# The keys' sum, rest and third part formed on GpSimd instead of VectorE, in a two-stream transformer kernel

**Profile.** How to read it: one execution, slowest core, us unless ns; L and a number is a source line. 1 busy time by engine, 2 the same in 40 slices (tenths; PEclk the granted TensorE clock), 3 DMA queues, 4 the chain that set the end, 5 groups by cost and what they waited for, 6 DMA issues and landing times.

```text
span 3805.1 us, 72572 instructions
## 1 busy us (share of the span) xinstructions
PE 3319.7 (87%) x21293; PEld 1989.2 (52%) x21508; DVE 2606.3 (68%) x7331; ACT 1670.3 (44%) x3059; POOL 1268.6 (33%) x2337
## 2 busy tenths in 40 slices
PE   6788898889898998989989899897988979889897
PEld 4454555455554555545555455554555545555454
DVE  4676766757677576775767757777667675677764
ACT  2436344354443543445435444354443444434534
POOL 4224332343223432234322343233422334233333
PEclk8899999999999999999999999999999999999998
DMA  2110100101101011020110201101001010010110
GB/s 58 23 24 21 23 7 21 42 2 24 27 2 43 2 24 26 2 43 2 24 26 3 43 1 24 26 7 38 6 19 27 19 26 12 13 23 20 21 23 4
DMA packets 62097, 78.06 MB, mean 21 GB/s; under 512 B 8264, under 2 KB 55888, under 8 KB 60048
## 3 DMA queue, kind: packets, MB, share of 16 engines
q1 hardware_dynamic: 59760, 71.55, 8.8%
q10 hardware_dynamic: 1920, 1.57, 0.1%
HBM read 9.13 MB, written 4.19 MB: 4 GB/s over the span
## 4 chain that ended last, share of the span: by engine, by line
PE 61%; DVE 21%; issue 8%; POOL 4%; ACT 4%; DMA 1%; ACTq 1%; DVEq 1%; POOLq 0%; SPq 0%
PE bank L739 8%; PE bank L835 7%; PE bank L733 7%; DVE nmax L1401 6%; PE bank L751 6%; PE bank L821 5%; PE bank L619 5%; PE bank L629 5%; PE bank L783 3%; PE bank L577 3%; DVE stats L1156 2%; PE bank L784 2%; DVE work L1342 1%; POOL roots L1058 1%; ACT work L988 1%
## 5 line engine op out<-in xcount | busy, mean ns | idle before, releaser
L1401 DVE TENSOR_REDUCE nmax<-bank 128x1 f32<-128x512 f32 (+3 forms) x1408 | 841.5, 636 | 242.3 <-PE bank L784 228.7
L988 ACT ACTIVATE work<-bank 128x512 f32<-128x512 f32 x1280 | 727.1, 601 | 491.1 <-PE bank L821 363.1
L1124 POOL TENSOR_SCALAR_AFFINE_SELECT work<-work 128x256 f32<-128x256 f32 (+1 forms) x1280 | 468.9, 370 | 1032.5 <-ACT work L988 1018.9
L1089 POOL TENSOR_TENSOR work<-work 128x512 f32<-128x512 f32 x384 | 513.3, 1340 | 673.3 <-DVE work L1342 528.1
L821 PE MATMUL bank<-Qs,Ks 128*128 128x256 bf16 (+3 forms) x1928 | 429.6, 300 | 97.9 <-DVE nmax L1401 85.5
L1342 DVE SCALAR_TENSOR_TENSOR work<-work,bank 128x512 f32<-128x512 f32 x384 | 262.7, 684 | 320.9 <-PE bank L739 302.0
L751 PEld LDWEIGHTS bank<-w,work 128*128 128x128 f32 x3072 | 391.3, 191 | 152.4 <-issue 126.8
L783 PE MATMUL bank<-Ks,Qs 128*128 128x128 bf16 (+2 forms) x1536 | 389.5, 287 | 89.4 <-DVE nmax L1401 62.6
L733 PE MATMUL bank<-xT,w 128*128 128x512 f32 x768 | 414.6, 622 | 17.8 <-ACT work L947 14.8
L944 ACT ACTIVATE work<-bank 128x512 f32<-128x512 f32 x384 | 228.4, 595 | 448.2 <-PE bank L733 447.7
L739 PE MATMUL bank<-xT,w 128*128 128x512 f32 x768 | 405.3, 610 | 22.2 <-DVE work L1342 22.1
(11 more groups left out here) (161 smaller groups left out, 4134.6 us busy)
## 6 DMA issues: line engine op xcount, KB each, us to landing
Qs<-Qs SPq DMA_DIRECT2D x64, 288.0 KB
Qs<-q_part SPq DMA_DIRECT2D x96, 128.0 KB
Ks<-k_part SPq DMA_DIRECT2D x288, 32.0 KB
Kd<-Ks SPq DMA_DIRECT2D x32, 216.0 KB
Qs<-Qs SPq DMA_DIRECT2D x64, 96.0 KB
Xin<-in_x SPq DMA_DIRECT2D x16, 256.0 KB, 5.5
out_x<-X SPq DMA_DIRECT2D x16, 256.0 KB, 2.3
w<-in_w SPq DMA_DIRECT2D x3, 768.0 KB, 6.2
```

What stands on the lines that cost most here:

```text
L988: A(E[s][:, m % RING, :], bank[:, ring_bank(("t", (g, u)), s), :], ACT.Exp, scale=float(HD) ** -0.5).then_inc(e_ready[s].sem, 1)
L1089: G.tensor_tensor(gT[s][:, u % GR, :], upT[s][:, u % 2, :], h1T[s][:, u % 2, :], ALU.mult)\
L1124: G.affine_select(out=v, in_=v, compare_op=ALU.is_ge, fill=0.0, base=0, pattern=pat, channel_multiplier=-1).then_inc(e_masked[s].sem, 1)
L1401: V_.tensor_reduce(nmax[s][:, g % 2, heads[0]:heads[0] + c, t], src, AX_X, ALU.max, negate=True).then_inc(mx_used[s].sem, 1)
```

**Starting point.**

| What | Value |
|---|---|
| measured time, median of 3 | 3803.87 us (3802.83 to 3807.02) |
| profiled execution, its own time | 3806.99 us |
| span of the profiled execution | 3805.1 us |
| TensorE matmul, busy | 3319.7 us, 87% |
| VectorE, busy | 2606.3 us, 68% |
| ScalarE, busy | 1670.3 us, 44% |
| GpSimd, busy | 1268.6 us, 33% |
| chain that ended last, shares | TensorE 61%, VectorE 21%, issue 8%, GpSimd 4%, ScalarE 4% |

**Computes.**

```python
def _layer1_block(x, ...):            # _L1_ffn_ref, called twice
    h = _rmsnorm(x, g1)
    q, k, v = h @ wq, h @ wk, h @ wv   # 16 query heads, 4 key/value heads of 8
    q = q * cos + _rotate_half(q) * sin
    k = k * cos + _rotate_half(k) * sin
    ...                                # causal softmax attention, @ wo
    x = x + attention
    return x + _moe(_rmsnorm(x, g2))   # 4 experts, hidden 384, top 2

x = x + 0.5 * _L0_ffn_ref(_layernorm(x))      # 8 experts
x = x + _L0_attn_ref(_layernorm(x))
x = x + 0.5 * _L0_ffn_ref(_layernorm(x))
x = x + 0.5 * _L1_ffn_ref(_layernorm(x))
x = x + _L1_attn_ref(_layernorm(x))           # linear attention
x = x + 0.5 * _L1_ffn_ref(_layernorm(x))
```

**Change tried.** In `pre`, VectorE keeps the two products of the keys with cosine and sine, which read the PSUM bank. The sum of these two, the difference from the first bf16 part, and the difference that is the third part go to GpSimd, with semaphores of their own. ScalarE still forms the first and the second part. VectorE forms the first rest of the queries in the tick in which it had summed the keys. The merge weights of five stages change, and the warming matmuls: two more at the start of `heads`, once the queries' parts are stacked, and one more in `linear`.

```diff
-    ATTN0_W = [3.5, 3.82, 3, 3.4, 3.31, 0.8, 1.39, 3.31, 5.82, 5.23]
-    MOE_W = [...] + [0.8, 1.3, 0.55, 2.55] + [1.3] * 5 + [0.44, 2.16, 1.3, 1.3]
+    ATTN0_W = [3.5, 3.82, 3, 3.4, 3.31, 0.8, 1.1, 3.31, 6.11, 5.23]
+    MOE_W = [...] + [0.8, 1.3, 0.55, 2.55, 1.3, 1.3, 0.54, 2.06, 1.3, 0.44, 2.16, 1.3, 1.3]
-    PRE_W = [0.16, 4.77, 0.52, 1.71, 2.97, 0.52, 1.84, 0.75, 0.81]
+    PRE_W = [0.19, 4.77, 0.52, 1.71, 2.97, 0.52, 1.84, 0.75, 0.69]
-    HEADS_W = [19.5] + [0.78] * 11 + [1.3] * 54
-    WARM = dict(..., linear=(4, 3, 1), ..., heads=(1, 0))
+    HEADS_W = [19.5, 0.23] + [0.78] * 10 + [1.85] + [1.3] * 53
+    WARM = dict(..., linear=(5, 3, 1), ..., heads=(1, 2))
...
 # ScalarE, pre: first part of the keys (the second likewise)
-                act.wait_ge(rope_ready[s].sem, rope_ready[s].at(n, 2))
-                A(k_part[s][:, 0, :], rope_ka[s][:, :], ACT.Copy).then_inc(part0_ready[s].sem, 1)
+                act.wait_ge(k_rope_ready[s].sem, k_rope_ready[s].at(n, 1))
+                A(k_part[s][:, 0, :], rope_ka[s][:, :], ACT.Copy).then_inc(k_part0_ready[s].sem, 1)
...
 # GpSimd, pre
                 yield from front(f, s, True, True)
-                yield from idle(PRE - FRONT)
+                yield
+                wait(k_rope_mul[s], n, 1)
+                G.tensor_tensor(rope_ka[s][:, :], rope_ka[s][:, :], rope_kb[s][:, :], ALU.add)\
+                    .then_inc(k_rope_ready[s].sem, 1)
+                yield
+                wait(k_part0_ready[s], n, 1)
+                G.tensor_tensor(k_rest[s][:, :], rope_ka[s][:, :], k_part[s][:, 0, :], ALU.subtract)\
+                    .then_inc(k_rest_ready[s].sem, 1)
+                yield
+                yield
+                wait(k_part1_ready[s], n, 1)
+                G.tensor_tensor(k_part[s][:, 2, :], k_rest[s][:, :], k_part[s][:, 1, :], ALU.subtract)\
+                    .then_inc(k_part2_ready[s].sem, 1)
+                yield
+                yield
...
 # VectorE, pre, after the queries' sum
                 yield
+                yield
                 dve.wait_ge(proj_ready[s].sem, proj_ready[s].at(n, 2))
                 V_.tensor_tensor(rope_kb[s][:, :], bank[HK:2 * HK, Y0[s], :], cossink[HK:2 * HK, :], ALU.mult)
                 V_.tensor_tensor(rope_ka[s][:, :], bank[0:HK, Y0[s], :], cossink[0:HK, :], ALU.mult)\
-                    .then_inc(rope_mul[s].sem, 1)
-                dve.wait_ge(rope_mul[s].sem, rope_mul[s].at(n, 2))
-                V_.tensor_tensor(rope_ka[s][:, :], rope_ka[s][:, :], rope_kb[s][:, :], ALU.add).then_inc(...)
-                yield
-                qk = ((rope_a, q_part, q_rest), (rope_ka, k_part, k_rest))
-                for c, (rope, part, rest) in enumerate(qk):
-                    ...   # rest = rope - part 0, one tick each
-                for c, (rope, part, rest) in enumerate(qk):
-                    ...   # part 2 = rest - part 1
+                    .then_inc(k_rope_mul[s].sem, 1)
+                dve.wait_ge(part0_ready[s].sem, part0_ready[s].at(n, 1))
+                V_.tensor_tensor(q_rest[s][:, :], rope_a[s][:, :], q_part[s][:, 0, :], ALU.subtract)\
+                    .then_inc(rest_ready[s].sem, 1)
+                yield
+                yield
+                dve.wait_ge(part1_ready[s].sem, part1_ready[s].at(n, 1))
+                V_.tensor_tensor(q_part[s][:, 2, :], q_rest[s][:, :], q_part[s][:, 1, :], ALU.subtract)\
+                    .then_inc(part2_ready[s].sem, 1)
+                yield
```

More of the change, by code:

```diff
@@ L109, in macaron_kernel @@
     FFN_W = [3.5, 3.82, 3] + [1.38] * 8 + [1.49, 0.49, 2.49, 1.38, 1.38, 0.65, 1.38, 1.1, 1.38, 1.79, 3.19, 2.08]
-    ATTN0_W = [3.5, 3.82, 3, 3.4, 3.31, 0.8, 1.39, 3.31, 5.82, 5.23]
-    MOE_W = [3.96, 3.1, 3.78, 4.13, 3.24, 2.99, 0.83, 1.3, 1.77] + [1.3] * 4 + [0.47, 2.13] + [1.3] * 6 + [0.8, 1.3, 0.55, 2.55] + [1.3] * 5 + [0.44, 2.16, 1.3, 1.3]
+    ATTN0_W = [3.5, 3.82, 3, 3.4, 3.31, 0.8, 1.1, 3.31, 6.11, 5.23]
+    MOE_W = [3.96, 3.1, 3.78, 4.13, 3.24, 2.99, 0.83, 1.3, 1.77] + [1.3] * 4 + [0.47, 2.13] + [1.3] * 6 + [0.8, 1.3, 0.55, 2.55, 1.3, 1.3, 0.54, 2.06, 1.3, 0.44, 2.16, 1.3, 1.3]
     LINEAR_W = [3.5, 3.82, 2.76, 1.32, 0.73, 1.7, 2.27]
     FRONT, FFN, ATTN0, MOE, LINEAR = len(FRONT_W), len(FFN_W), len(ATTN0_W), len(MOE_W), len(LINEAR_W)
-    PRE_W = [0.16, 4.77, 0.52, 1.71, 2.97, 0.52, 1.84, 0.75, 0.81]
+    PRE_W = [0.19, 4.77, 0.52, 1.71, 2.97, 0.52, 1.84, 0.75, 0.69]
     PRE = len(PRE_W)
@@ L125, in macaron_kernel @@
     assert KV % 2 == 0
-    HEADS_W = [19.5] + [0.78] * 11 + [1.3] * 54
-    WARM = dict(ffn=(0, 4, 2), attn0=(2, 0, 0), linear=(4, 3, 1), moe=(0, 0, 0), pre=(1, 2, 0), out=(0,), heads=(1, 0))
+    HEADS_W = [19.5, 0.23] + [0.78] * 10 + [1.85] + [1.3] * 53
+    WARM = dict(ffn=(0, 4, 2), attn0=(2, 0, 0), linear=(5, 3, 1), moe=(0, 0, 0), pre=(1, 2, 0), out=(0,), heads=(1, 2))
     MX_AT = {mx_tick(g, u): (g, u) for g in range(KV) for u in range(MXU)}
@@ L370, in macaron_kernel @@
         proj_ready = rises("proj_ready", 3)
[L371 to L376, removed]
+        rope_mul = rises("rope_mul")
+        rope_ready = rises("rope_ready")
+        part0_ready = rises("part0_ready")
+        rest_ready = rises("rest_ready")
+        part1_ready = rises("part1_ready")
+        part2_ready = rises("part2_ready")
+        k_rope_mul = rises("k_rope_mul")
+        k_rope_ready = rises("k_rope_ready")
+        k_part0_ready = rises("k_part0_ready")
+        k_rest_ready = rises("k_rest_ready")
+        k_part1_ready = rises("k_part1_ready")
+        k_part2_ready = rises("k_part2_ready")
         v_ready = rises("v_ready")
@@ L524, in pre @@
                 yield
-                readies = (part0_ready, part1_ready, part2_ready)
+                q_readies = (part0_ready, part1_ready, part2_ready)
+                k_readies = (k_part0_ready, k_part1_ready, k_part2_ready)
                 def queries(a):
-                    sp.wait_ge(readies[a][s].sem, readies[a][s].at(n, 1))
+                    sp.wait_ge(q_readies[a][s].sem, q_readies[a][s].at(n, 1))
                     sp.dma_start(Qs[s][a * HD:(a + 1) * HD, :, :], q_part[s][:, a, :]).then_inc(q_stacked[s].sem, 16)
                 def keys(a):
-                    sp.wait_ge(readies[a][s].sem, readies[a][s].at(n, 2))
+                    sp.wait_ge(k_readies[a][s].sem, k_readies[a][s].at(n, 1))
                     for c in range(PART):
@@ L964, in pre @@
                 yield
-                act.wait_ge(rest_ready[s].sem, rest_ready[s].at(n, 2))
-                A(k_part[s][:, 1, :], k_rest[s][:, :], ACT.Copy).then_inc(part1_ready[s].sem, 1)
+                act.wait_ge(k_rest_ready[s].sem, k_rest_ready[s].at(n, 1))
+                A(k_part[s][:, 1, :], k_rest[s][:, :], ACT.Copy).then_inc(k_part1_ready[s].sem, 1)
                 yield
@@ L1368, in pre @@
                 V_.tensor_tensor(rope_ka[s][:, :], bank[0:HK, Y0[s], :], cossink[0:HK, :], ALU.mult)\
-                    .then_inc(rope_mul[s].sem, 1)
-                dve.wait_ge(rope_mul[s].sem, rope_mul[s].at(n, 2))
-                V_.tensor_tensor(rope_ka[s][:, :], rope_ka[s][:, :], rope_kb[s][:, :], ALU.add).then_inc(rope_ready[s].sem, 1)
+                    .then_inc(k_rope_mul[s].sem, 1)
+                dve.wait_ge(part0_ready[s].sem, part0_ready[s].at(n, 1))
+                V_.tensor_tensor(q_rest[s][:, :], rope_a[s][:, :], q_part[s][:, 0, :], ALU.subtract)\
+                    .then_inc(rest_ready[s].sem, 1)
                 yield
-                qk = ((rope_a, q_part, q_rest), (rope_ka, k_part, k_rest))
-                for c, (rope, part, rest) in enumerate(qk):
-                    dve.wait_ge(part0_ready[s].sem, part0_ready[s].at(n, c + 1))
-                    V_.tensor_tensor(rest[s][:, :], rope[s][:, :], part[s][:, 0, :], ALU.subtract).then_inc(rest_ready[s].sem, 1)
-                    yield
-                for c, (rope, part, rest) in enumerate(qk):
[L1379 to L1383, removed]
+                yield
[3 more added lines that the diff above has]
+                yield
                 dve.wait_ge(proj_ready[s].sem, proj_ready[s].at(n, 3))
```

**Outcome.** The kernel now needs 0.87% more time.

The changed kernel took 3839.17 us (median of 4 runs, 3834.95 to 3844.74) against 3805.44 us before in the same comparison: a ratio of 1.0087, with a 95% interval of 1.007 to 1.0105. That is 34 us slower, where 3790 us had been forecast.

A forecast was written before the change was run, and what follows sets the result against it. TensorE, 87% busy, was taken to bound the kernel, though waiting for VectorE where the change acts. Terms of -22 (VectorE's gain), +5 (warming) and +3 us (held GpSimd work) gave -14 us: 3790 us, range 3766 to 3816.

The forecast's parts named there:

- The gain: On VectorE, three key operations leave each of 32 projections, 65 us in all; one operation's worth counts, 0.7 us each, 22 us.
- GpSimd's cost: On GpSimd, 33% busy, the three key operations at 1.34 us each add 4.0 us per projection, 129 us in all.
- The keys' longer chain: In the projections, the keys' chain grows about 2 us, but copies issued over 4.26 us let the third part come later.
- Warming costs 5 us: In attention and linear stages, 80 added warming matmuls, 24 us if all on the path; most fall into waits, 5 us counted.
- Products and masks held behind the keys on GpSimd: On GpSimd, expert products or masks held behind the keys' work were counted as 3 us lost.
- the rival that led to 3830 us: GpSimd's new operations hold the other stream's products, 1.34 us per projection, 43 us; chance of slower by over 0.2%: 0.24.
- the sum itself: Whole kernel: gain, warming and held GpSimd work added as -22 + 5 + 3 = -14 us.

**Why the prediction was wrong.**

The forecast was 3790 us, with 3766 to 3816 as its range, and the kernel took 3839 us, 34 us more than before (ratio 1.0087, 1.007 to 1.0105). The clock does not explain it: the mean granted clock of the four runs was 0.957 to 0.963, with a median of 0.961, against 0.959 in the kernel before.

**The main cause.** Moving the keys' operations to GpSimd held up work that was not moved, in two ways. VectorE's operation at which they meet is the last one on the queries, the difference that is their third bf16 part.

- *A wait behind the slower sum.* ScalarE's in-order program kept the keys' first part ahead of the queries' second part. The first had come to depend on GpSimd's sum (1.61 us on average, 0.76 on VectorE before). ScalarE stood idle 83.2 us in all in front of it (46.9 before), and VectorE waited 44.7 us for the queries' second part, where it had not waited at all.
- *A stretch.* That wait brought VectorE's third part, which reads two SBUF tensors, into the time of two GpSimd operations in a row, and it took 1.89 us on average instead of 0.67, 39 us more over the 32. The other stream's product of the expert layer on VectorE stood behind it, and TensorE behind that: its matmuls waited 35.8 us for that product, 22.1 before.

With nothing changed but the order of these two operations on ScalarE, the kernel took 3800.9 us against 3806.6 us before (ratio 0.9986, 0.9976 to 0.9996): the whole loss is gone. With only the stretch taken away, by giving VectorE's operation one operand from PSUM (the queries' rest is left out of it), it took 3816.1 us, so the stretch cost 23 us, and TensorE's matmuls waited 18.7 us for the product. With the order of the two ScalarE operations swapped as well it took 3801.7 us, so the wait cost another 14 us. In these last two kernels TensorE's matmuls waited as long for VectorE's product (18.7 and 19.0 us), but for ScalarE's operations 51.9 us with the wait and 39.2 us without it. So by the traces the wait cost its time on ScalarE, whose program held the other stream's operations too, rather than as idle time of VectorE. This is read from the traces; no run takes away the wait of one engine and leaves that of the other.

The Trainium skill, in SBUF — State Buffer, section "SBUF: two separate sides", says that VectorE and GpSimd share a port pair as an exclusive lock, which a VectorE instruction with two SBUF inputs needs against a GpSimd instruction that reads SBUF, and that the loser waits for the whole instruction. The traces agree: in a late projection the operation with two SBUF inputs took 2.52 us and ended 0.55 us after GpSimd's second operation, and with one SBUF input it took 0.69 us at the same place.

Point by point:

- **The gain: three operations of 0.67 us leave VectorE at each projection, 65 us in all, and one of the three counts, 22 us.** The first size was too small, as the three took 75.9 us (the sum and the third part 0.76 and 0.94 us on average), and the second too large. With 52 us of this work left out of VectorE and given to nobody, the kernel took 3796.2 us, 10 us less than before (ratio 0.9976, 0.9962 to 0.9991). The 22 us had rested on an interval of 3.56 us between two units of the expert layer on TensorE, beside the keys' work on VectorE, where others took 2.69 us. But that interval holds TensorE's own projection of the values too, 0.98 us of matmuls that follow the others without a wait, and it is 3.56 us again in the changed kernel (3713.27 to 3716.83) with one key operation less on VectorE in it. An interval beside an operation was read as caused by it.
- **GpSimd's cost: about 4.0 us per projection.** It took 1.61 + 1.15 + 1.47 = 4.23 us; this term was sound in size. The Trainium skill, in GPSIMD Engine Reference, section "4.1 Engine selection", puts elementwise operations with two inputs on GpSimd at about twice VectorE's time; here the keys' rest took 1.148 us against 0.672 us, 1.7 times.
- **The keys' longer chain is hidden behind the copies of their parts.** The runs bear this out: TensorE's matmuls waited for the keys' stacked operand once, 3.0 us, in the changed kernel, and as long with the new order alone and no work moved.
- **Warming costs 5 us.** The new order and the warming matmuls alone took 3805.0 us against 3805.8 us (ratio 0.9998, 0.9986 to 1.001): no cost. The median granted clock was 0.965 in these runs, against 0.959, without a gain in time.
- **Products and masks held behind the keys on GpSimd: 3 us, and 43 us in the rival that led to 3830 us.** The rival came near the measured time for the wrong reason. GpSimd's program is the same in the kernel with ScalarE's order swapped, and so is its wait for the keys' first part (21.7 us in all, 22.8 in the changed kernel), but that kernel took 3800.9 us. So GpSimd's order cannot have held the other stream by 43 us. Whether it costs 3 us was not measured by itself.
- **The step that failed** is the sum itself: it counted what left VectorE and what GpSimd gained, and took the untouched operations as they were. Neither ScalarE's order behind the moved sum (14 us) nor the stretch of VectorE's operation beside GpSimd's (23 us) had a term; both stood at nothing. The trace before the change had a sign of the second. The 1.34 us that the forecast used for an elementwise operation on GpSimd was a mean with a median of 1.27 and a maximum of 2.14 us (first line, min/median/max in ns), and two products in a row, the first begun while VectorE ran the keys' rest, took 3.82 us together, 1.3 us more than twice the median. With the keys' operations gone from VectorE, in the changed kernel, the longest of the 384 took 1.28 us. Before the change:

```profile
L1089 POOL TENSOR_TENSOR work<-work x384: 1261/1270/2142, 212.7 to 3798.7; 128x512 f32<-128x512 f32 x192
...
3682.62 0.67 DVE L1376 TENSOR_TENSOR work<-work,k_part 32x512 f32<-32x512 f32 x1
...
3682.90 3.82 POOL L1089 TENSOR_TENSOR work<-work 128x512 f32<-128x512 f32 x2 [2.04 <-DVE work L1342]
```

What stays open is how the 34 us divide exactly. 23 and 14 us are differences of medians of kernels that each spread over 10 to 27 us; by the ratios to the kernel before they are 26 and 11 us. The median granted clock rose from 0.9605 with the PSUM operand alone to 0.964 with the wait taken away as well, and how much of the 14 us came with it is not shown. A gain from the freed VectorE lies against both costs, and its size is not shown either: the best kernel with the work moved took 3800.9 us, and the kernel with the same order and warming and no work moved 3805.0 us, with intervals that overlap (0.9976 to 0.9996 and 0.9986 to 1.001).

**What to carry to other kernels.**

When part of a chain moves to a slower engine, follow every in-order program that the chain passes through: an independent operation queued behind one that waits for the moved work inherits its delay, and here one swap on ScalarE was worth 38 us (3839.2 to 3800.9). Look at where the moved operations fall against VectorE's operations with two SBUF inputs, as they can stretch one another; a group whose mean rises without a change of its code, or lies well above its median, is the sign. Before moving work off an engine to free it, leave the work out once and see what the most is that it can bring.

**What the runs showed of the hardware that had not been expected.**

- An operation of VectorE with two SBUF inputs that was already held did not go next. In a late projection of the changed kernel it had started at 3718.47 us, GpSimd's first operation ended at 3719.21, its second started at 3719.18 and ran to 3720.44, and VectorE's ended at 3720.99. It took 2.52 us, against 0.67 us undisturbed; the median of the 32 was 2.15 us.
- The stretch goes the other way too. The keys' third part on GpSimd took 1.60 us when it came behind VectorE's held operation, and 1.14 to 1.15 us in all 32 cases once VectorE's operation had one operand from PSUM.
- GpSimd's time hardly depended on the partitions, as far as two different operations over 512 columns show: the rest of the keys took 1.148 us with 32 partitions, the expert product 1.269 us with 128.
- On VectorE, 8 columns instead of 512 still took 148 to 155 ns in the median and up to 352 ns on average, so an operation of 0.7 us can't be made free by cutting its columns.
